# Two of x's four token tiles moved from SyncE's DMA queue to ScalarE's, in an adaLN transformer block on 8 cores

**Profiler page.** The page is one execution under the profiler, slowest core; times in us unless marked ns, Lnnn a source line. Parts: engine busy times, 40 slices in busy tenths (PEclk is TensorE's granted clock), DMA queues, the critical chain, the costliest instruction groups (busy, mean ns, idle before and its releaser), DMA issues.

```text
span 310.1 us, 4238 instructions; the slowest of 8 cores (309.0 to 310.1 us)
## 1 busy us (share of the span) xinstructions
PE 301.6 (97%) x1446; PEld 253.9 (82%) x1446; DVE 224.4 (72%) x396; ACT 185.7 (60%) x355; POOL 128.9 (42%) x113
## 2 busy tenths in 40 slices
PE   7799999999999999999999999999999999999993
PEld 7788888888888888888878888888887999888882
DVE  2788888878788877969888867759777857333335
ACT  5268468767758686665586695855881446353210
POOL 1143945889564555637275546544510210000002
PEclk9999999999999999999999999999999999999999
DMA  7992993266552961565143451300410009500003
GB/s 175 325 310 74 214 255 110 66 207 159 183 179 71 302 197 64 177 200 200 60 179 88 152 151 53 136 0 0 151 54 0 3 4 301 205 0 3 0 2 137
DMA packets 12727, 39.90 MB, mean 129 GB/s; under 512 B 1824, under 2 KB 2080, under 8 KB 12192
## 3 DMA queue, kind: packets, MB, share of 16 engines
q1 hardware_dynamic: 12272, 39.21, 41.2%
q10 hardware_dynamic: 432, 0.40, 0.4%
HBM read 38.55 MB, written 1.05 MB: 128 GB/s over the span
## 4 chain that ended last, share of the span: by engine, by line
PE 93%; DMA 3%; issue 1%; DVE 1%; SPq 1%; POOL 0%; POOLq 0%
PE bank L1021 87%; DMA w_int<-wmod_cols 3%; PE bank L1037 2%; PE bank L1152 1%; PE bank L1099 1%; PE bank L1161 1%; PE bank L1249 1%; SPq L307 1%; POOL res L445 0%; PE bank L1127 0%; PE bank L1102 0%; PE bank L1148 0%; PE bank L1132 0%; POOLq L79 0%; DVE hF L1001 0%
## 5 line engine op out<-in xcount | busy, mean ns | idle before, releaser
L1021 PE MATMUL bank<-hT_hl,w_hl 128*128 128x512 f32 (+1 forms) x676 | 153.0, 382 | 0.1
L1021 PEld LDWEIGHTS bank<-hT_hl,w_hl 128*128 128x128 f32 x676 | 123.5, 188 | 24.8 <-issue 0.5
L379 POOL TENSOR_TENSOR w_hl<-wqkv_raw,w_hl 128x512 fp32r<-128x512 f32 x48 | 61.7, 1300 | 32.2 <-ACT w_hl L470 28.7
L1021 PE MATMUL bank<-wo_hl,v_hl 128*128 128x512 f32 x208 | 50.0, 390 | 0.0
L501 ACT ACTIVATE bank<-bank,neg_max 128x512 f32<-128x512 f32 x62 | 40.8, 658 | 11.0 <-DVE neg_max L714 11.0
L1021 PE MATMUL bank<-k_hl,q_hl 128*128 128x512 f32 x192 | 46.1, 389 | 0.0
L1021 PEld LDWEIGHTS bank<-wo_hl,v_hl 128*128 128x128 f32 x208 | 38.9, 188 | 8.0
L714 DVE TENSOR_REDUCE neg_max<-bank 128x1 f32<-128x512 f32 x64 | 41.9, 687 | 0.8 <-PE bank L1021 0.6
L1021 PEld LDWEIGHTS bank<-k_hl,q_hl 128*128 128x128 f32 x192 | 36.0, 188 | 7.5
L400 POOL TENSOR_TENSOR wo_hl<-wo_raw,wo_hl 128x512 fp32r<-128x512 f32 x16 | 20.6, 1296 | 30.5 <-ACT wo_hl L484 30.5
L405 POOL TENSOR_TENSOR v_hl<-v_sum,v_hl 128x512 fp32r<-128x512 f32 x15 | 19.4, 1296 | 24.9 <-ACT v_hl L531 24.7
(11 more groups left out here) (140 smaller groups left out, 385.2 us busy)
## 6 DMA issues: line engine op xcount, KB each, us to landing
w_int<-wffn SPq DMA_DIRECT2D x15, 768.0 KB, 5.8
wqkv_raw<-wqkv SPq DMA_DIRECT2D x15, 512.0 KB, 5.4
wqkv_raw<-wqkv SPq DMA_DIRECT2D x18, 256.0 KB, 4.3
wo_raw<-wo SPq DMA_DIRECT2D x16, 256.0 KB, 3.8
wqkv_raw<-wffn SPq DMA_DIRECT2D x3, 768.0 KB, 5.5
w_int<-wmod_cols SPq DMA_DIRECT2D x4, 512.0 KB, 9.4
hF<-wmod_rows SPq DMA_DIRECT2D x4, 512.0 KB, 9.4
res<-x SPq DMA_DIRECT2D x4, 256.0 KB, 4.2
```

Of the source, the lines that this page charges most:

```text
L379: return pool.tensor_tensor(w_hl[:, h % 2, LO, cols], wqkv_raw[:, h % 2, a, :, :].rearrange("p k n -> p (k n)"), as_f32(w_hl[:, h % 2, HI, ...
L1021: ins = pe.matmul(out_, lhsT_hl(left), rhs_hl(right), start=start and n == 0, stop=stop and n == len(passes) - 1)
```

**Starting point.**

| | before |
|---|---|
| time, median of 3 runs | 312.05 us (311.86 to 312.19) |
| the profiled execution's own time | 311.86 us |
| its span, slowest core | 310.1 us |
| spans of the 8 cores | 309.0 to 310.1 us |
| mean granted TensorE clock of the cores | 0.995 to 1.000 of full speed |
| TensorE busy | 301.6 us, 97% of the span |
| VectorE / ScalarE / GpSimd busy | 72% / 60% / 42% |
| chain of waits that ended last | PE 93%, DMA 3%, issue 1%, DVE 1%, SPq 1% |
| DMA, 8:10 us | 326 GB/s, engines 95% busy |

**Task.**

```python
# per batch element: x (512, 512), c (512,)
mod = (silu(c) @ wmod).reshape(6, 512)         # sa, ca, ga, sb, cb, gb
ga = (2 * (ga >= 0) - 1) * maximum(abs(ga), 0.25); gb likewise
h = layernorm(x) * (1 + ca) + sa
x = x + ga * attention(h, w_qkv, w_o)          # 16 heads of 128
h = layernorm(x) * (1 + cb) + sb
x = x + gb * ffn(h)                            # down(silu(gate(h)) * up(h)), 1408 wide, integer weights
```

**Patch.** x's tiles 0 and 2 stay on SyncE, directly followed by chunk 0 of the columns; tiles 1 and 3 are issued by ScalarE, in front of c. Sizes, semaphores and all compute instructions stay as they are.

```diff
+X_ON_SP, X_ON_ACT = (0, 2), (1, 3)
...
-            for t in range(ST):
+            for t in X_ON_SP:
                 sp.dma_start(res[:, t, :], x_v[t, :, :]).then_inc(d_x[t], 16)
             for k in range(KT):
                 sp.dma_start(cols_in[:, k, :, :, :], wmod_cols[k, :, :, :, :]).then_inc(d_cols[k], 16)
...
         @block.scalar
         def _(act):
+            for t in X_ON_ACT:
+                act.dma_start(res[:, t, :], x_v[t, :, :]).then_inc(d_x[t], 16)
             act.dma_start(cT[:, :], c).then_inc(d_c, 16)
             act.preload_act_table(ACT.Silu)
             act.wait_ge(d_c, 16)
```

**Effect.** Change in run time: +0.73%.

| | before | after |
|---|---|---|
| time, median | 312.0 us (12 runs) | 314.86 us (12 runs) |
| ratio to the kernel before | | 1.0073, 95% interval 1.0052 to 1.0094 |
| profiled execution's own time | 311.86 us | 314.79 us |
| span, slowest core | 310.1 us | 313.0 us |
| spans of the 8 cores | 309.0 to 310.1 us | 309.0 to 313.0 us |

The ratio compares the fast runs of both kernels (one of the 12 before took 333.33 us in a slower state of the chip), so it is not the quotient of the two medians.

A forecast was written before the change was run, and what follows sets the result against it. The prediction held the kernel bound by its first loads until 23 us, then by TensorE almost without a gap. 312.05 us less 0.4 us from the ramp gave about 311.7 us, between 310.9 and 312.9 us.

The forecast's parts named there:

- faster or no change: Whole kernel: faster by over 0.2% had chance 0.36, within 0.2% 0.42; slower by over 0.2% had 0.22.
- The front decides, and the loss reaches the end whole: First loads, until 23 us: they bound the kernel, so time won or lost there should reach the end nearly whole.
- Two SyncE issues fewer give 0.4 us: Load ramp: chunk 0 issued about 0.9 us earlier, of which 0.4 us gained, as engines are 28% busy before 2.5 us.
- cS moves to about 8 us: ScalarE's cS, ready to start at 3.72 us, should move to about 8 us because c stands behind two x tiles.
- The slack: ScalarE before its normalisation: idle 5.33 us, so a delay of 4.3 us still fits, with 1 us to spare.
- The strongest way to the other side: ScalarE's queue: tile 3 and c land 1 us later, statistics, preparation and transposes slip, 313.0 us; slower by over 0.2% 0.22.

**Why the prediction was wrong.**

The prediction was 311.7 us, between 310.9 and 312.9 us, with faster or no change as the likely outcomes. Measured were 314.86 us against 312.0 us, a ratio of 1.0073 (1.0052 to 1.0094).

**The main cause.** TensorE's first real work came later, TensorE stood idle in front of it, and on five of eight cores its clock fell from 2.4 to 1.2 GHz (granted 0.50, seen between 12 and 16 us). That work is 16 column matmuls, which need chunk 0, the first 512 KB of wmod's columns, and cS = silu(c). c, 2 KB, used to be issued at 0.75 us and landed 2.9 to 3.6 us later. Behind the two x tiles it is issued at 1.67 us and lands 7.4 to 9.9 us later, so cS starts at 9.07 to 11.61 us instead of 3.64 to 4.41. TensorE's warm-up ends at 8.7 to 9.9 us. Its idle time after it grew from at most 1.56 us to as much as 3.02 us, and on all five cores that fell it was cS that ended it.

The slowest core sets the time. On the core with the 313.0 us span the delay adds up from the trace: 0.96 us of later start and 1.66 us of slower matmuls and transposes make 2.62 us, all of which reach the end. So the clock is the larger part there. The change with 64 warm-up transposes instead of 48 points the same way: c came as late as ever (cS at 9.69 to 11.70 us), no core fell, and the ratio was 1.0014 (0.9998 to 1.0029) instead of 1.0073. It ran on another chip, and the kernel before was not run with 64.

That c alone makes the loss is not shown. With x left on SyncE and only c moved behind chunk 0, cS was as late on average as in the change, three cores fell, and the ratio was 1.0023 (0.9995 to 1.0052). With x split as in the change and c issued first on SyncE the ratio was 1.0026 (0.9997 to 1.0056). Neither reaches the change's 1.0073 (1.0084 when repeated on another chip). What the split adds is seen in the change's own traces: on one core of each pair the first x tile took 5.0 to 5.7 us to land, when with x left on SyncE it took 2.6 to 3.9 us on every core, and chunk 0 was late there too. On two of the three slowest cores chunk 0 landed at 11.05 and 10.95 us, only 0.4 and 0.6 us ahead of c; an estimate from these times and the end of the warm-up (8.98 and 8.85 us) is that with c early TensorE would still have waited about 2 us. On the third, chunk 0 was there at 9.15 us and c was the whole wait.

- **The front decides, and the loss reaches the end whole.** Right: the gapless stretch began 2.62 us later and the span grew 2.9 us.
- **Two SyncE issues fewer give 0.4 us.** Wrong, it gave nothing that the traces show. Chunk 0 was issued 0.93 us earlier (1.65 for 2.58 us) and took 1.0 us longer on average: it landed at 9.8 us on average, before at 9.7. The last x statistics ended at 8.67 us on average, before at 8.52. From 2.5 to 4 us the engines were 96% busy, and an earlier place in a full stream was worth nothing. The Trainium skill, "DMA: Bandwidth & Descriptors", section "Issuing engines are not separate DMA queues", says that transfers of all issuing engines run on the same 16 DMA engines and interleave; the traces agree, as c alone on GpSimd's queue still took 7.5 to 9.1 us to land.
- **cS moves to about 8 us.** The term that was mis-sized. It came at 9.07 to 11.61 us, 1.1 to 3.6 us later. The estimate let c land about with the last x tile; in fact it landed behind chunk 0, by 0.2 to 0.9 us on seven cores and by 2.0 us on one.
- **The slack was checked on ScalarE only.** This is the step that failed. The 5.33 us of idle time before the normalisation were real, but TensorE also waits for cS, and its slack ended sooner: before, the column matmuls started at 10.77 us on the slowest core. At 8 us cS would have been harmless; at 11.47 us it was not. The last normalisation did move, from 11.79 to 14.12 us, but it was not what the chain ended on: it was done at 14.92 us, when the first transposes had just begun at half clock.
- **The clock was left out.** Every row of the kernel before showed 1.00, and the prediction took waiting time at its face value. On a core that fell the wait cost 1.5 to 3.2 us more than itself: from cS to the gapless stretch took 12.95 us at the full clock, 14.47 and 16.14 us with the fall. The Trainium skill, "TensorE: Matmul & The Clock Gate", section "What's actually happening", names the two levels, idle 1.2 GHz and busy 2.4 GHz; the granted 0.50 and 1.00 agree.
- **The strongest way to the other side** named tile 3 and c, both 1 us late, with 313.0 us. The side was right and c was a cause, but tile 3 was on time on average, the path was TensorE's wait for its column matmuls and not ScalarE's preparation, and the price was too low by the clock.

**What fell among the later explanations.** With c issued first on ScalarE cS was early again (3.54 to 5.00 us), and the kernel was slower still, ratio 1.0150: tile 3, now third on that queue, had its statistics done only at 10.42 to 12.35 us. So it is not c as such that is slow: whatever ScalarE issued third, at 1.67 us, came late. Nor is it ScalarE's queue alone: with c by itself on GpSimd's queue, issued at 1.80 us, cS still came at 9.30 to 10.93 us (ratio 1.0032, 1.0010 to 1.0055, beside 1.0084 for the change on the same chip). So the tiles in front of c on its own queue do not by themselves explain its delay.

**What stays open.** How much of the loss is c's and how much the split's: with c early and x split the ratio 1.0026 is not resolved from 1, and tile 0 was issued 0.45 us later in that kernel. Why the split made the first tile late on just one core of each pair. What 64 transposes would do for the kernel before, which also lost the clock on one core in its second profile. How the DMA engines share themselves between queues: strict turns by transfer do not fit c on GpSimd's queue, and shares by bytes or by smaller pieces were not told apart. Nor is it known why one core falls after 1.84 us of idle time (or 1.70 us, in the kernel before) while another kept its clock after 1.98 us.

**What to carry to other kernels.**

A tiny load that something early depends on should be issued ahead of the bulk loads. Moving them in front of it to save issue time put it behind nearly everything, and so did a late place on each of the three queues that were tried. An earlier issue is worth nothing where the DMA engines are full, and splitting the first loads over two queues can spread the cores although the average stays. When an input moves, list every engine that waits for it, not only the one that issues or first reads it. Where TensorE bridges the loads with a warm-up, ask what a later input does to the idle time behind it: if the clock falls, the wait costs more than its length, and on eight cores one that falls is enough.

**What the runs showed of the hardware that was not expected.**

- The landing time of a 2 KB load depended on what had been issued before it on all queues, and hardly on its own queue. Issued at 0.75 us, first on ScalarE: 2.8 to 4.2 us. Issued at 1.19 us behind one tile on ScalarE: 5.2 to 7.9 us. Issued at 1.67 us behind two tiles on ScalarE, with chunk 0 third on SyncE: 7.4 to 10.1 us. Issued at 1.80 us alone on GpSimd's queue: 7.5 to 9.1 us. Issued at 3.06 us on SyncE behind chunk 0: 6.8 to 8.0 us. The DMA engines need not be busy yet: on the slowest core of the change they moved nothing up to 2.0 us, and c, issued at 1.67 us, took 9.8 us.
- A 256 KB tile issued at 1.67 us as ScalarE's third transfer landed 8.0 to 10.0 us later with c in ScalarE's first place and 8.2 to 10.9 us with c in its second. The tile in SyncE's fourth place before, issued at 2.11 us, took 5.5 to 6.1 us, though more was in front of it on its queue.
- With x's tiles 0 and 1 in the first places of the two queues, the first one landed 5.0 to 6.3 us after its issue on exactly one core of each pair (0/1, 2/3, 4/5, 6/7), and 3.0 to 3.4 us after it on the other, in the change, its repeat and the four variants with these tiles first. Which of the two it was changed from kernel to kernel.
- The clock fell after idle times of 1.6 to 3.1 us that followed a warm-up of transposes, and lengthening that warm-up by 16 transposes kept it on all eight cores. Other cores kept the clock after 1.84 and 1.98 us.
- The warm-up transposes themselves sped up: on the slowest core of the change 7 of them ran in each us from 3 to 5 us and 12 in each from 6 to 8 us, though the granted clock reads 1.00 in all these rows. Its end, and with it the idle time, differed between cores by over 1 us (8.7 to 9.9 us).
